# A graph convolution with one-hot matmuls: dst one-hots compared out of PSUM, and a product moved behind an addition

## The diff under test

`make_D` reads the dst column from `TC_ps` and no more from ScalarE's copy of it in `XT`; it still waits for that copy (`T_set`), and raises a new semaphore, `D_set`. The two functions of TensorE that write `TC_ps` anew wait for `D_set` where they waited for `T_set`. The product of attributes and weights leaves `make_X` for a function of its own, which VectorE runs behind the addition of the step's first output (`add_O(n, j)`), ahead of `make_LW(n, par, j + 2)` and `make_S`.

```diff
--- before.py
+++ after.py
@@ -276,6 +276,7 @@
         SL_set = sem("SL_set")
         T_ready = sem("T_ready")
         T_set = sem("T_set")
+        D_set = sem("D_set")
         LW_set = sem("LW_set")
         Mr_ready = sem("Mr_ready")
         Mr_set = sem("Mr_set")
@@ -292,7 +293,7 @@
                   *((s, TURNS) for s in (u_set, lo_set, block_set, H_set, second_set, pay_set, rank_set, rel_set, far_set, pos_set)),
                   (first_set, TURNS), (rest_set, TURNS), (cum_ready, 3 * TURNS), (picked_set, 3 * TURNS),
                   (OH_set, PE_CH * TURNS), (R_ready, PE_CH * TURNS), (SL_set, STEPS * TURNS),
-                  (T_ready, STEPS * (TURNS + 1)), (T_set, STEPS * (TURNS + 1)),
+                  (T_ready, STEPS * (TURNS + 1)), (T_set, STEPS * (TURNS + 1)), (D_set, STEPS * (TURNS + 1)),
                   *((s, NB * (TURNS + 1)) for s in (LW_set, Mr_ready, Mr_set, O_ready, O_added))]
 
         def scatters(n, s):
@@ -751,10 +752,12 @@
                 dve.wait_ge(edges_in[es], (n + 1) * 80)
                 after(dve, Ms_ready, g * 2 - 2)
                 dve.tensor_tensor(q_s[:, xs, :], dst_g[:, es, :], base[:, bass.ds(g + TURNS, 1)].to_broadcast([P, CH]), ALU.subtract).then_inc(q_set, 1)
-                dve.tensor_tensor(X_s[:, xs, :, WIN_S:ONE], ea_s[:, es], w_s[:, es, :].unsqueeze(2).to_broadcast([P, CH, D]), ALU.mult)
                 dve.wait_ge(q_set, g + 1)
                 dve.tensor_tensor(X_s[:, xs, :, 0:WIN_S], ramp[:, 0:WIN_S].unsqueeze(1).to_broadcast([P, CH, WIN_S]),
                                   q_s[:, xs, :].unsqueeze(2).to_broadcast([P, CH, WIN_S]), ALU.is_equal).then_inc(X_set, 1)
+
+            def weigh_attributes(es, xs):
+                dve.tensor_tensor(X_s[:, xs, :, WIN_S:ONE], ea_s[:, es], w_s[:, es, :].unsqueeze(2).to_broadcast([P, CH, D]), ALU.mult)
 
             def make_S(g, es, xs):
                 dve.tensor_tensor(S_s[:, xs], src_bc[:, es, :].rearrange("p (k j) -> p k j", k=CH),
@@ -821,7 +824,7 @@
                 h, xs = HIS[s + 1] - HIS[s], (par + s) % 2
                 dve.wait_ge(T_set, n * STEPS + s + 1)
                 dve.tensor_tensor(XT[0:SLOTS, xs, 0:h, 0:WIN_R], ramp[0:SLOTS, 0:WIN_R].unsqueeze(1).to_broadcast([SLOTS, h, WIN_R]),
-                                  XT[0:SLOTS, xs, 0:h, WIN_R + V:WIN_R + V + 1].to_broadcast([SLOTS, h, WIN_R]), ALU.is_equal)
+                                  TC_ps[0:SLOTS, 0:h * TC].rearrange("p (h c) -> p h c", c=TC)[:, :, V:V + 1].to_broadcast([SLOTS, h, WIN_R]), ALU.is_equal).then_inc(D_set, 1)
 
             def make_LW(n, par, j):
                 h0, k = HB[j]
@@ -879,6 +882,9 @@
                         pick(n + 1, s - 1)
                     if two:
                         add_O(n, j)
+                    if scatters(n, s + 1):
+                        weigh_attributes((s + 1) % STEPS, (par + s + 1) % 2)
+                    if two:
                         make_LW(n, par, j + 2)
                     if scatters(n, s + 1):
                         make_S(t + 1, (s + 1) % STEPS, (par + s + 1) % 2)
@@ -912,11 +918,13 @@
 
             def one(main):
                 def head():
+                    dve.sem_inc(D_set, STEPS)
                     dve.sem_inc(LW_set, NB)
                     dve.sem_inc(O_added, NB)
                     places(0, 0, 1)
                     make_H(0)
                     make_X(0, 0, 0, 0)
+                    weigh_attributes(0, 0)
                     make_S(0, 0, 0)
                     pieces_rest(0, 0)
                     for h in range(len(COUNTS)):
@@ -1018,7 +1026,7 @@
                 g0, groups = COUNTS[h]
                 pe.wait_ge(H_set, m + 1)
                 if not (isinstance(n, int) and n == 0):
-                    pe.wait_ge(T_set, n * STEPS + s + 1)
+                    pe.wait_ge(D_set, n * STEPS + s + 1)
                 after(pe, picked_set, m * 3 + h)
                 for g in range(groups):
                     k0 = (g0 + g) * RC
@@ -1043,7 +1051,7 @@
                 fixed = isinstance(n, int)
                 if s == 0:
                     pe.wait_ge(SL_set, n * STEPS)
-                pe.wait_ge(T_set, n * STEPS + s)
+                pe.wait_ge(D_set, n * STEPS + s)
                 if s == 0:
                     pe.wait_ge(picked_set, min(n, TURNS - 1) * 3 if fixed else n * 3)
                 if s >= 2 and not (fixed and n > TURNS - 2):
```

## The program it belongs to

```python
def reference(x, src, dst, edge_attr_32, edge_weight, W, b):   # x 6250 x 128, 206250 edges, 32 attributes
    h = relu(layernorm(x))
    agg = segment_sum(edge_weight[:, None] * h[dst], src, 6250)
    agg_e = segment_sum(edge_weight[:, None] * edge_attr_32, src, 6250)
    return x + concatenate([agg, agg_e], axis=1) @ W + b       # W 160 x 128
```

## Baseline

| | |
|---|---|
| measured, median of 3 | 2087.52 us (2082.59 to 2088.78) |
| the profiled execution | 2085.82 us, span 2084.0 us |
| TensorE matmul (PE) busy | 1737.4 us, 83% |
| VectorE (DVE) busy | 1766.5 us, 85% |
| ScalarE (ACT) busy | 1089.2 us, 52% |
| GpSimd (POOL) busy | 1655.2 us, 79% |
| mean granted TensorE clock | 0.97 of full speed |
| DMA | 196.94 MB, mean 95 GB/s |

### Profiler output for the unedited kernel

The page is one execution under the profiler, slowest core; times in us unless marked ns, Lnnn a source line. Parts: engine busy times, 40 slices in busy tenths (PEclk is TensorE's granted clock), DMA queues, the critical chain, the costliest instruction groups (busy, mean ns, idle before and its releaser), DMA issues.

```text
span 2084.0 us, 44336 instructions
## 1 busy us (share of the span) xinstructions
PE 1737.4 (83%) x14437; PEld 1543.3 (74%) x14437; DVE 1766.5 (85%) x4539; ACT 1089.2 (52%) x2581; POOL 1655.2 (79%) x997
## 2 busy tenths in 40 slices
PE   2588888888888888888889888888888888888871
PEld 1477777777777777777778777777787777777761
DVE  5588898888988988888888888988988889888755
ACT  2365555555555555555555555555555555555520
POOL 4188888888888888888888888888888888888881
PEclk8799999999999999999999999999999999999975
DMA  8655555555555555555555555555555555555437
GB/s 230 212 100 86 82 89 80 83 92 84 92 83 82 91 78 89 87 82 87 87 82 77 91 83 83 91 86 82 91 78 85 91 84 93 83 76 83 57 36 255
DMA packets 302227, 196.94 MB, mean 95 GB/s; under 512 B 111012, under 2 KB 268981, under 8 KB 301480
## 3 DMA queue, kind: packets, MB, share of 16 engines
q0 software_dynamic: 139968, 63.11, 32.5%
q1 hardware_dynamic: 160396, 126.30, 22.3%
q10 hardware_dynamic: 1626, 4.59, 0.7%
HBM read 114.20 MB, written 80.31 MB: 93 GB/s over the span
## 4 chain that ended last, share of the span: by engine, by line
PE 53%; DVE 19%; DMA 9%; issue 9%; POOL 5%; SPq 1%; ACT 1%; POOLq 0%; DVEq 0%; ACTq 0%
PE Mr_ps L1062 15%; PE Or_ps L1072 13%; DVE area_x L832 8%; DMA table<-area_g,index 8%; PE R_ps L1039 8%; PE Ys_ps L1014 7%; PE Ms_ps L1004 6%; POOL table L658 5%; PE TC_ps L1053 3%; DVE OH L818 2%; DVE xb_sb L840 2%; DVE area_x L823 2%; DVE rank L804 1%; DVE area_g L760 1%; DMA area_g<-table 1%
## 5 line engine op out<-in xcount | busy, mean ns | idle before, releaser
L658 POOL DMA_INDIRECT table<-area_g,index x972 | 1634.2, 1681 | 373.3 <-issue 225.0
L1062 PE MATMUL Mr_ps<-area_x 125*128 125x128 f32 x3136 | 472.4, 290 | 207.4 <-DVE area_x L832 202.8
L1062 PEld LDWEIGHTS Mr_ps<-area_x 125*128 125x128 f32 x3136 | 391.9, 193 | 304.7 <-DVE area_x L832 291.5
L840 DVE TENSOR_TENSOR xb_sb<-xb_sb,Or_ps 128x384 f32<-128x384 f32 (+1 forms) x480 | 281.8, 587 | 230.5 <-PE Or_ps L1072 226.7
L1072 PE MATMUL Or_ps<-G_r,area_x 128*128 128x128 f32 x3136 | 446.4, 281 | 16.7 <-DVE xb_sb L840 16.7
L832 DVE SCALAR_TENSOR_TENSOR area_x<-ramp,area_x 125x128 f32<-125x128 f32 x1568 | 451.9, 346 | 0.0
L1039 PE MATMUL R_ps<-OH,pay 128*101 128x512 bf16 (+1 forms) x1920 | 439.4, 337 | 3.2 <-DVE OH L818 2.4
L550 ACT COPY area_x<-Mr_ps 128x384 f32<-128x384 f32 (+1 forms) x480 | 244.6, 510 | 340.0 <-PE Mr_ps L1062 330.0
L1072 PEld LDWEIGHTS Or_ps<-G_r,area_x 128*128 128x128 f32 x3136 | 393.5, 194 | 19.2 <-issue 19.2
L818 DVE TENSOR_SCALAR OH<-wide,pos,valid 128x1226 bf16<-128x1226 f16 x640 | 390.2, 610 | 0.1
L521 ACT COPY area_g<-Ys_ps 128x387 f32<-128x387 f32 x324 | 156.5, 483 | 384.6 <-DMA table<-area_g,index 271.0
(11 more groups left out here) (114 smaller groups left out, 1009.3 us busy)
## 6 DMA issues: line engine op xcount, KB each, us to landing
src_bc<-src_by_chunk_rows SPq DMA_DIRECT2D x162, 384.0 KB
ea_s<-in_edge_attr_dram SPq DMA_DIRECT2D x162, 96.0 KB
table<-area_g,index POOLq DMA_INDIRECT x972, 3.5
ea_r<-in_edge_attr_dram SPq DMA_DIRECT2D x32, 320.0 KB
table<-zeros SPq DMA_DIRECT2D x3, 3136.0 KB, 15.7
G_s<-g_rows SPq DMA_DIRECT2D x162, 32.0 KB, 3.5
area_h<-table SPq DMA_DIRECT2D x7, 448.0 KB, 9.5
area_x<-table SPq DMA_DIRECT2D x7, 448.0 KB, 10.9
```

What stands on the lines that cost most here:

```text
L658: pool.indirect_dma_start(tables[r], bass.IndirectOffsetOnAxis(index[:, s, k:k + 1], 0), rows[:, s, k, 0:F], None, bounds_check=bound, oob ...
L840: dve.tensor_tensor(xb_sb[:, h0:h0 + k, :], xb_sb[:, h0:h0 + k, :], Or_ps[:, 0:k * P].rearrange("p (k c) -> p k c", c=P), ALU.add).then_in ...
L1062: last = pe.matmul(Mr_ps[:, i * P:(i + 1) * P], XT[0:SLOTS, (par + s) % 2, h0 + i - HIS[s], 0:P], LW[0:SLOTS, (par + 1 + j) % 2, i, :], st ...
```

## On the chip

Change in run time: +1.6%.

The changed kernel takes 2116.19 us (median of four runs, 2116.05 to 2119.43) and the kernel before, beside it, 2085.06 us: a ratio of 1.016, with a 95% interval of 1.014 to 1.018. It is 31 us slower, and outside the range of the forecast.

A forecast was written before the change was run, and what follows sets the result against it. GpSimd's scatters were taken to bound the kernel, so 0 of the 57 us from the moved product reaches the end, and VectorE could give back at most some 23 us. Forecast 2085.5 us, range 2068 to 2099 us.

The forecast's parts named there:

- Step one: GpSimd's 972 scatters set the pace: 1634.2 us plus 225.0 us of issue gaps, 1859 us of a 2084 us span.
- Step two: ScalarE, 300 to 1800 us: its 222.0 us of waiting for scatters to free row slots is slack, about 15%.
- Step three: Moving VectorE's 353 ns product starts ScalarE's scaling and the first addition 0.35 us earlier per step, 57 us, all in slack.
- Step four: VectorE's comparison of dst one-hots, 1151 ns for 960 columns, should cost the same out of PSUM.
- Step five: TensorE holds TC_ps about 1.2 us later, hidden because the following matmul needs VectorE's one-hots anyway.
- The way to the other side: Shifted order lengthens each GpSimd scatter by 20 ns, adding 20 us, to 2107 us; slower by over 0.3% had chance 0.17.

## Looking back

### Why the prediction was wrong

It forecast 2085.5 us, no difference, with GpSimd as the engine that sets the pace and everything else in its shadow. Measured were 2116.19 us against 2085.06 us; a kernel slower by over 0.3% had been given a chance of 0.17.

**The main cause.** The product of attributes and weights was moved from a place behind which VectorE waited anyway into a stretch of a step where TensorE waits for VectorE. Between the first addition of a step and the left operand of its third window sum it delays that operand by the 0.27 us from its start to the start of the next instruction. TensorE waits 1.31 instead of 1.04 us, and the second addition comes 3.44 instead of 3.17 us after the first. With the product moved alone the kernel took 2118.36 us; with the comparison out of PSUM alone it took 2080.09 us. With the product put behind the left operand instead of ahead of it, it took 2091.96 us.

**The sum.** 160 steps x 0.27 us are 43 us. That is the distance between the two kernels when GpSimd has half of its scatters to do: 2112.36 - 2069.60 = 42.8 us. The full kernels are only 31 us apart, because the half of the scatters that was left out costs the faster one more: 2085.14 - 2069.60 = 15.5 us before, 2116.19 - 2112.36 = 3.8 us after. 42.8 - 15.5 + 3.8 = 31.1 us.

**Step one, that GpSimd sets the pace: wrong, and the step that failed.** It rested on GpSimd's 1859 us of scatters and issue gaps in a span of 2084 us and on its nearly absent waits for VectorE, and it is why the moved product was priced at 0 us. With half of the scatters left out of the kernel before, a turn took 59.32 us instead of 59.41 us, and the whole kernel gained 0.8%. GpSimd looked full for another reason: a scatter undisturbed takes 1.55 us and the gap 0.30 us, so the 30 of a turn need 55.5 us, but scatters are stretched by stalls on VectorE and by landings, and they fill a turn of 59.4 us as they fill one of 61.0 us. Why the stalls come out at just the length of the turn in both kernels is not shown. Behind the first turn GpSimd was also always behind with 20 us of ready work or more (up to 29 us before and 27 us after, from an index to the first scatter that uses it), which is why it hardly ever waited; a backlog hides a follower. The step was not far off: seven turns of the kernel before took 59.9 to 61.8 us instead of the median 59.44 us, and with half of the scatters these were gone, so there the scatters did hold the rest back.

**Step two, that ScalarE's 222.0 us of waiting for scatters is slack of the loop: wrong.** With half of the scatters left out, 15.5 us in all was what the kernel before gained, in the turns that had been held back. The loop's own path, TensorE for Or_ps, VectorE's addition and operand, TensorE for Mr_ps, has no slack: in every step each of the two engines at some point stands waiting for the other. The waits of TensorE on the left operand (153.1 us of 1500 us) and of VectorE on Or_ps (153.9 us) stood in the same view as the rows that were used, and were passed over.

**Step three, that moving a 353 ns product is worth up to 0.35 us a step, all hidden: wrong in sign.** It counted what starts earlier (ScalarE's scaling and the first addition) and not what starts later (the left operand). What starts earlier gained nothing, since the first addition waits for Or_ps: its idle time grew from 0.60 to 1.06 us in the step whose timeline was read, and in the median turn by 0.14 to 0.19 us in each step but the last. Nor was it 0.35 us that came free: the product had filled part of the wait of the comparison with `q_s` for its operand. That comparison begins 0.20 us behind `q_s` instead of 0.34 us, so only 0.15 us earlier.

**Step four, that the comparison costs the same out of PSUM: right.** 1147 ns against 1151 ns. **Step five, that TensorE's wait for the comparison on the shared bank is hidden: right**, 2080.09 us with it.

**The way to the other side, 2107 us by scatters 20 ns longer: near in time, wrong in mechanism.** They did become longer, by 32 ns, and 972 x 32 ns is 31 us, the whole loss to the microsecond. But with half of them gone the loss was still there, and larger (42.8 us). An agreement of sums between a follower and the leader is no evidence, since both have the same period.

### What to carry to other kernels

Before an engine is called the one that sets the pace, ask whether its instructions are at their shortest. One that is never idle but whose instructions vary in length may be filling time that another loop gives it, and leaving out half of its work tells the two apart. In an in-order engine a moved instruction is priced by the next wait that it is put in front of: find in the timeline which engine waits for which around the old place and the new one, and move work only from ahead of an operand that another engine is waiting for to ahead of a wait of its own.

### What the runs showed of the hardware

Scatters on GpSimd become longer beside certain instructions of VectorE, as if held at their start until such an instruction ends. The changed kernel, its timelines of GpSimd and VectorE:

```profile
1112.03 2.53 POOL L659 DMA_INDIRECT table<-area_g,index  x1 [0.30 <-DMA table<-area_g,index]
...
1112.18 0.95 DVE L763 TENSOR_TENSOR area_g<-src_bc,src_s 128x768 f32<-128x768 f32 x1
...
1116.75 1.55 POOL L659 DMA_INDIRECT table<-area_g,index  x1 [0.30 <-issue]
```

The undisturbed scatter takes 1.55 us. The one that starts as the comparison of `src_bc` with `src_s` does takes 0.98 us more, and the comparison ends 1.10 us after the scatter's start. Over all scatters of the trace before, the time above 1.55 us is 128 us; of the 481 that are longer by over 0.03 us, 462 are so by the time from 0.13 us after their start to the end of a VectorE instruction, within 0.03 us (424 of 519 after, where the sum is 159 us). The Trainium skill, SBUF — State Buffer, section Who interferes with whom, says that a VectorE instruction with two inputs in SBUF contends with a GpSimd instruction that reads SBUF. This trace agrees, with 2.53 us beside 1.55 us, if a scatter, whose index and rows lie in SBUF, counts as such an instruction. The same section says that a VectorE instruction with at most one SBUF input outside the two-port modes does not contend. Here the comparison of dst one-hots out of SBUF ended 45 of the stalls before (16.9 us), and the one out of PSUM none after.

The two kernels with half of their scatters show this at the same moment of a step. A scatter begins 0.4 us after the comparison does, first with the source in SBUF, then in PSUM (GpSimd's and VectorE's timelines of each):

```profile
1507.10 1.15 DVE L823 TENSOR_TENSOR area_x<-ramp,area_x 125x960 f32<-125x960 f32 x1
1507.49 2.17 POOL L658 DMA_INDIRECT table<-area_g,index  x1 [6.68 <-DVE index L768]
...
1501.48 1.15 DVE L826 TENSOR_TENSOR area_x<-ramp,TC_ps 125x960 f32<-125x960 f32 x1
1501.88 1.55 POOL L659 DMA_INDIRECT table<-area_g,index  x1 [6.74 <-DVE index L771]
```

Of the scatters that began during this comparison (960 columns), 123 of 124 were longer than 1.58 us with the source in SBUF, and 0 of 123 with it in PSUM. One group of the trace before does not fit: the addition of `Or_ps` behind `pos`, with one input in PSUM, ended 29 of the stalls, while no addition elsewhere ended one; why is not known. Two inputs in SBUF are not needed either: the making of `OH`, with one tensor in SBUF, ended 242 of them.

The 5 us that the PSUM comparison alone seems to gain (ratio 0.9957 to 0.9998) are not in the usual turn, whose median is 59.53 us beside 59.44 us. They go with the longer turns: behind the second, none is over 59.9 us, where the kernel before has five of 61.0 to 61.8 us. Whether the missing stalls are the reason was not tried.
